# Layer-1 block attention of a two-layer transformer: score banks by kind of key, values by quarters, output weights loaded before the last pair of heads

### Which function is being tuned?

```python
# per sequence; layer 0 (linear attention, int8-range FFN) comes first
x = x + L1_attn(layernorm(x)); x = x + L1_ffn(layernorm(x))

def L1_attn(x):                        # 16 heads of 64, blocks of 64 tokens, 32 blocks
    q, k, v = x @ W.T + b, split in heads
    out_rows  = softmax(q[blocks 0, 31] . k(all) / 8) @ v(all)          # "row" items
    out_local = softmax(q[block n] . k(blocks n-1, n, n+1) / 8) @ v     # 192 keys
    out_gk    = softmax(q[block n] . k(blocks 0, 31) / 8) @ v           # 128 keys
    final = out_local + out_gk; blocks 0 and 31 are replaced by out_rows
    return final @ Wo.T + bo

def L1_ffn(x):                         # activations rounded to 8 bits, ternary weights
    h = bit_linear(x, w1); h = silu(depthwise_conv1d(h)); return bit_linear(h, w2)
```

### What does the change do?

Each score buffer holds the local keys of both blocks in its first bank and the global keys of both in its second; each bank has its own signals from TensorE to VectorE, to ScalarE and back. Values are projected in four quarters of 256 columns, one ahead of pair 0, the others in pairs 0 and 1, 2 and 3, 4 and 5. The fill of each pair is spread so that it ends earlier (divisor 29 for 35). The output weights go to another place and come in eight DMAs once pairs 0 to 3 are done, and between them GpSimd adds the output bias to the residual `xs`, where a one-row matmul added it before. In pair 7 VectorE divides items 0 to 6 and GpSimd 7 to 15. The negated mean of the norm moves from VectorE to ScalarE. The first FFN weights are loaded in pieces in another order.

```diff
 # a1_order
-        out += [("P", "v", 0, t, 0, ND) for t in range(4 * c, 4 * c + 4)]
+        out += [("P", "v", 0, t, 0, ND) for t in range(2 * c, 2 * c + 2)]
...
-                    if p < 4:
-                        todo.append(("P", "v", 1, 4 * p + c))
+                    if p < 6:
+                        todo.append(("P", "v", p // 2 + 1, 4 * (p % 2) + c))
...
-                part((2 * (i % A1_ITEMS) + 1) * n // 35)
+                part(min(n, (2 * (i % A1_ITEMS) + 1) * n // 29))
 # GpSimd
-                g.wait_ge(s_pj, n_proj)
-                g.dma_start(wo[:, :, :], wo_d).then_inc(w_o, 16)
-                g.dma_start(bo, bo_d.rearrange("a (j c) -> a j c", j=ND)).then_inc(s_bo, 16)
+                g.wait_ge(s_av, 4 * NT)
+                g.wait_ge(s_ar, 8)
+                g.wait_ge(s_bo, 16)
+                for j in range(ND):
+                    g.dma_start(wo[:, j:j + 1, :], wo_d[:, j:j + 1, :]).then_inc(w_o, 16)
+                    for ti in (2 * j, 2 * j + 1):
+                        g.tensor_tensor(xs[:, ti, :], xs[:, ti, :], bo[:, :], ALU.add).then_inc(s_xb, 1)
+                    if j == 3:
+                        projections(7)
                 for it in order:
-                    if it[0] == "X" and it[1] == 7 and it[2] < 16:
+                    if it[0] == "X" and it[1] == 7 and it[2] >= A1_OWN:      # A1_OWN = 7
 # TensorE
-                        for j in range(j0, j1):
-                            if kind == "v":
-                                mm = t.matmul(pj[:, n % 2, :], lnT[:, j, 128 * c:128 * (c + 1)],
-                                              wv[:, j, :], start=(j == 0), stop=(j == ND - 1))
+                        if kind == "v":
+                            for y, j in [(x // ND, x % ND) for x in range(2 * j0, 2 * j1)]:
+                                tt = 2 * c + y
+                                mm = t.matmul(pj[:, n % 2, 256 * y:256 * (y + 1)],
+                                              lnT[:, j, 128 * tt:128 * (tt + 1)], wv[:, a % 2, j, :],
+                                              start=(j == 0), stop=(j == ND - 1))
...
-                        t.wait_ge(s_x, item(pr, m) - 1)
-                        for u in range(2):
-                            # local scores of block u, then global scores of block u, one bank each block
+                        scores_free(t, pr, m, 0)          # wait_ge(s_x, 2 * item(pr, m) - 3 + x)
+                        for n in blocks:                  # local scores of both blocks, bank 0
...
+                        mm.then_inc(s_S, 1)
+                        scores_free(t, pr, m, 1)
+                        for n in blocks:                  # global scores of both blocks, bank 1
...
-                        mm = t.matmul(pj[:, n % 2, :], one[:, :], bo[:, 4 * n2:4 * n2 + 4, :],
-                                      start=False, stop=True)
 # ScalarE
-                        s.wait_ge(s_mx, item(pr, m) + 1)
+                        s.wait_ge(s_mx, 2 * item(pr, m) + 1)
                         ... exponentials of the local keys of both blocks, then_inc(s_x, 1)
+                        s.wait_ge(s_mx, 2 * item(pr, m) + 2)
                         ... exponentials of the global keys of both blocks, then_inc(s_x, 1)
 # VectorE
-                        v.wait_ge(s_S, item(pr, m) + 1)
+                        v.wait_ge(s_S, 2 * item(pr, m) + 1)
                         ... maxima of the local keys, now with then_inc(s_mx, 1)
+                        v.wait_ge(s_S, 2 * item(pr, m) + 2)
                         ... maxima of the global keys, then_inc(s_mx, 1)
```

More of the change, by code:

```diff
@@ L791, in _ @@
                     g.dma_start(wqk[:, i, :, :, :], wqk_d[i, :, :, :, :]).then_inc(w_qk[i], 16)
-                g.dma_start(wv[:, :, :], wv_d[0, :, :, :]).then_inc(w_v, 16)
+                for i in range(2):
+                    g.dma_start(wv[:, i, :, :], wv_d[i, :, :, :]).then_inc(w_v[i], 16)
             @blk.sync
@@ L955 @@
 A1_ITEMS = 18
+A1_OWN = 7
 def a1_order():
@@ L1030, in emit_l1attn @@
     freed = [(x, by[:n + 1].count(x)) for n, x in enumerate(by)]
-    n_pre = 24
+    n_pre = 16
     last_qk = [banked[("P", "k", pr, 3)] for pr in range(8)]
-    last_v = [banked[("P", "v", hf, NT - 1)] for hf in range(2)]
+    first_v = banked[("P", "v", 0, 7)]
     n_proj = sum(it[0] == "P" for it in users)
@@ L1037, in item, with scores_free @@
         return A1_ITEMS * pr + (m + 2) % A1_ITEMS
+    def scores_free(e, pr, m, x):
+        if item(pr, m) >= 2:
+            e.wait_ge(s_x, 2 * item(pr, m) - 3 + x)
     with contextlib.ExitStack() as es:
@@ L1055, in emit_l1attn @@
         gv = sb("gv", [128, 512], BF16)
[L1056 to L1060, removed]
+        row = [place(nc, p + f"row{i}", kb, [128, T], BF16) for i, kb in enumerate((104, 108, 32))]
+        rowT = [place(nc, p + f"rowT{i}", kb, [128, T], BF16) for i, kb in enumerate((108, 68, 36))]
+        row, rowT = [row[0]] * 6 + row[1:], [rowT[0]] * 6 + rowT[1:]
+        lx = [place(nc, p + f"lx{i}", kb, [128, D], F32) for i, kb in enumerate((120, 112, 40))]
+        q1c = place(nc, p + "q1c", 44, [128, 2, D], BF16)
+        bo = place(nc, p + "bo", 64, [128, D], F32)
         neg = sb("neg", [128, NT], F32)
@@ L1077, in emit_l1attn @@
         cst, s_bia, s_bo, s_b2 = sem("cst"), sem("bia"), sem("bo"), sem("b2")
+        s_xb = sem("xb")
         w_o = sem("wo")
@@ L1097, in _ @@
             def _(g):
-                g.memset(one[:, :], 1.0)
                 g.memset(N.rstd[:, NT:NT + 1], LN_EPS)
@@ L1104, in _, with projections @@
                 g.wait_ge(s_pj, n_pre)
-                g.dma_start(wv[:, :, :], wv_d[1, :, :, :]).then_inc(w_v, 16)
-                for pr in range(2, 8):
+                g.dma_start(wv[:, 0, :, :], wv_d[2, :, :, :]).then_inc(w_v[0], 16)
+                def projections(pr):
                     g.wait_ge(s_pj, signalled[("P", "k", pr - 2, 3)] + 1)
@@ L1109, in _ @@
                                 wqk_d[pr, :, :, :, :]).then_inc(w_qk[pr % 2], 16)
-                g.wait_ge(s_pj, n_proj)
-                g.dma_start(wo[:, :, :], wo_d).then_inc(w_o, 16)
-                g.dma_start(bo, bo_d.rearrange("a (j c) -> a j c", j=ND)).then_inc(s_bo, 16)
+                for pr in range(2, 7):
+                    projections(pr)
+                    if pr == 4:
+                        g.wait_ge(s_pj, signalled[("P", "v", 1, 7)] + 1)
+                        g.dma_start(wv[:, 1, :, :], wv_d[3, :, :, :]).then_inc(w_v[1], 16)
+                g.wait_ge(s_pj, signalled[("P", "v", 2, 7)] + 1)
+                g.dma_start(bo[:, :], bo_d.broadcast_to([128, D])).then_inc(s_bo, 16)
+                g.wait_ge(s_av, 4 * NT)
[7 more added lines that the diff above has]
+                        projections(7)
                 for it in order:
-                    if it[0] == "X" and it[1] == 7 and it[2] < 16:
+                    if it[0] == "X" and it[1] == 7 and it[2] >= A1_OWN:
                         m, q = it[2], (112 + it[2]) % A1_RING
-                        g.wait_ge(s_rr, m + 1)
-                        for u in range(1 if m == 0 else 0, 2):
+                        g.wait_ge(s_rr, m - A1_OWN + 1)
+                        for u in range(2):
                             lo = 64 if u == 0 else 0
@@ L1138, in _ @@
                         w = 16 * pr + m
-                        if pr == 7:
-                            sp.wait_ge(s_p7, m + 1)
+                        if pr == 7 and m >= A1_OWN:
+                            sp.wait_ge(s_p7, m - A1_OWN + 1)
                         else:
@@ L1170, in _ @@
                                 pj_out(t, n - 2)
-                        for j in range(j0, j1):
-                            if kind == "v":
-                                mm = t.matmul(pj[:, n % 2, :], lnT[:, j, 128 * c:128 * (c + 1)],
-                                              wv[:, j, :], start=(j == 0), stop=(j == ND - 1))
-                            else:
+                        if kind == "v":
[4 more added lines that the diff above has]
+                                              start=(j == 0), stop=(j == ND - 1))
+                        else:
+                            for j in range(j0, j1):
                                 mm = t.matmul(pj[:, n % 2, :], wqk[:, a % 2, int(kind == "k"), j, :],
@@ L1182, in _ @@
                         _, pr, m = it
-                        t.wait_ge(s_x, item(pr, m) - 1)
-                        for u in range(2):
-                            n = 2 * m + u
-                            if n == 0:
-                                continue
+                        blocks = [n for n in (2 * m, 2 * m + 1) if n > 0]
+                        scores_free(t, pr, m, 0)
+                        for n in blocks:
+                            c0 = 192 * (n % 2)
                             for h in range(2):
@@ L1230, in _ @@
                         w, y = 16 * pr + m, m % 2
-                        if m == 0 and pr in (0, 4):
```

(55 more changed lines are left out.)

97 lines of the change are left out of this document (51 added, 46 removed).

### What does the profiler show before the change?

The page is one execution under the profiler, slowest core; times in us unless marked ns, Lnnn a source line. Parts: engine busy times, 40 slices in busy tenths (PEclk is TensorE's granted clock), DMA queues, the critical chain, the costliest instruction groups (busy, mean ns, idle before and its releaser), DMA issues. The chain is left out here.

```text
span 1893.6 us, 31694 instructions; the slowest of 8 cores (1882.2 to 1893.6 us)
## 1 busy us (share of the span) xinstructions
PE 1687.8 (89%) x10544; PEld 756.2 (40%) x10716; DVE 1184.2 (63%) x2063; ACT 881.5 (47%) x1916; POOL 105.6 (6%) x180
## 2 busy tenths in 40 slices
PE   5888899879999999999888888775879999899999
PEld 2333333334444444444433333332334444444444
DVE  3667767674544645426548877884986888884433
ACT  2546555641110011112217777884755887863321
POOL 1000000000000000000000000004620000000000
PEclk9999999989999999999999998996989999999999
DMA  9301122409873698720025666755216222332441
GB/s 230 85 23 57 49 65 60 118 26 230 226 188 99 206 205 251 185 44 1 1 38 92 99 92 100 112 97 101 33 27 202 74 71 78 115 127 71 134 131 47
DMA packets 182940, 198.35 MB, mean 105 GB/s; under 512 B 124288, under 2 KB 157184, under 8 KB 173952
## 3 DMA queue, kind: packets, MB, share of 16 engines
q1 hardware_dynamic: 176096, 163.69, 31.8%
q0 software_dynamic: 6688, 32.64, 10.8%
HBM read 166.01 MB, written 33.55 MB: 105 GB/s over the span
## 5 line engine op out<-in xcount | busy, mean ns | idle before, releaser
L831 PE MATMUL f0R<-lnT,wgu 128*128 128x512 bf16 x1505 | 332.1, 381 | 3.2 <-PEq L281 1.6
L1612 PE MATMUL g1hp<-q1T,t 128*128 128x512 bf16 (+1 forms) x1097 | 228.3, 364 | 14.7 <-DVE g1a L1754 11.6
L831 PEld LDWEIGHTS f0R<-lnT,wgu 128*128 128x128 bf16 x1536 | 150.5, 98 | 183.5 <-issue 4.0
L872 ACT ACTIVATE f0si<-f0R 128x1024 bf16<-128x1024 f32 x48 | 49.1, 1023 | 360.5 <-PE f0R L831 360.5
L1638 PE MATMUL g1hp<-g1t,q1T 128*128 128x512 fp8e4 x896 | 193.6, 379 | 0.0
L1176 PE MATMUL a1pj<-lnT,wqk 128*128 128x512 bf16 x472 | 143.5, 403 | 24.4 <-ACT a1qT L1303 16.0
L916 DVE TENSOR_TENSOR f0hT<-f0si,f0R 128x1024 bf16<-128x1024 bf16 x48 | 58.6, 1221 | 169.3 <-PE f0R L831 169.1
L1612 PEld LDWEIGHTS g1hp<-q1T,t 128*128 128x128 fp8e4 x1120 | 101.2, 98 | 141.0 <-issue 28.8
L1317 ACT ACTIVATE a1pp<-a1S,a1nm 128x192 bf16<-128x192 f32 x248 | 106.7, 430 | 63.8 <-DVE a1nm L1392 58.6
L1638 PEld LDWEIGHTS g1hp<-g1t,q1T 128*128 128x128 bf16 x896 | 87.7, 98 | 105.7
L520 ACT ACTIVATE a0bq<-a0S,a0qb 128x1024 bf16<-128x1024 f32 (+3 forms) x128 | 96.9, 789 | 53.1 <-PE a0S L424 52.7
(11 more groups left out here) (236 smaller groups left out, 2832.5 us busy)
## 6 DMA issues: line engine op xcount, KB each, us to landing
f0wst<-g1w_d SPq DMA_DIRECT2D x48, 1024.0 KB, 6.3
a0wst<-g1w_d SPq DMA_DIRECT2D x32, 512.0 KB, 3.5
q1T<-hs_scr SPq DMA_DIRECT2D x7, 2048.0 KB, 11.4
hs_scr<-g1hsp SPq DMA_DIRECT2D x26, 512.0 KB, 3.2
wgu<-f0wgu_d POOLq DMA_DIRECT2D x24, 512.0 KB, 7.2
xs<-x SPq DMA_DIRECT2D x8, 1024.0 KB, 12.4
t_scr<-f0wt SPq DMA_DIRECT2D x32, 256.0 KB, 4.0
xo<-xs SPq DMA_DIRECT2D x16, 512.0 KB, 10.8
```

The source lines that it names most:

```text
L831: mm = t.matmul(R[:, k % 4, 512 * n2:512 * (n2 + 1)], wgu[:, cc % 3, x, j, :], lnT[:, j, t0 + 512 * n2:t0 + 512 * (n2 + 1)], start=(j == 0 ...
L1612: mm = t.matmul(hc[:, n % 2, a:b], t1[:, c, j, :], q1T[:, j, a:b], start=(j == 0), stop=(j == ND - 1))
```

### How fast was the old version?

| what | value |
|---|---|
| time, median of 3 runs (lowest, highest) | 1896.25 us (1895.34, 1979.54) |
| the profiled execution's own time | 1895.12 us |
| its span, slowest core | 1893.6 us |
| spans of all cores | 1882.2 to 1893.6 us |
| TensorE busy | 1687.8 us (89%) |
| VectorE busy | 1184.2 us (63%) |
| ScalarE busy | 881.5 us (47%) |
| GpSimd busy | 105.6 us (6%) |
| layer-1 attention, front projections | 935 to 987 us of the span |
| pairs 0 to 6 | 987 to 1279 us |
| pair 7 up to the first output projection | 1279 to 1310 us |
| rest of pair 7, output projection, norm, rounding | 1310 to 1421 us |

### What happened to the run time?

Change in run time: +0.79%.

The changed kernel is a little slower. Its ratio to the kernel before is 1.0079, with a 95% interval of 1.0064 to 1.0095: about 15 us more on 1897 us. Its runs took 1909.26, 1913.10 and 1913.22 us; three more, in which the cores of a die got a lower clock, as happens in some executions of either kernel, are left out of the ratio and of all that follows. The profiled execution took 1913.22 us, its slowest core 1911.7 us.

What follows compares the result with a forecast made beforehand. Each stage has its own limit: TensorE in the front, short waits between TensorE, VectorE and ScalarE in pairs 0 to 6, transpose waits before the output projection. Savings of 11, 3, 6 and 4 us sum to 24: 1872 us, range 1856 to 1887.

Steps and rivals of the forecast that it cites:

- the case against: Pairs 4 to 6: GpSimd's additions and loads slow VectorE and transposes, narrower value matmuls cost more; 1908 us, no chance given.
- The last pair: Before the first output projection: earlier weight loads and VectorE dividing seven items cut 31 us to about 20, 11 saved.
- The front: Front projections: a quarter of value work, about 14 us, moves to pairs 4 and 5; 11 us return, 3 saved.
- Signals by bank: All pairs: ScalarE begins after the first of two reductions instead of waiting for the second; 6 us saved.
- The tail: From the first output projection on: the 32 bias matmuls go, nearer 7 us pipelined, of which 4 us are kept.

### Why was the prediction right or wrong?

The prediction was 1872 us, range 1856 to 1887; the kernel stands at about 1912. That is within 2% of the kernel before, to which the prediction gave 0.82, but on the side where it did not look for it. The wrong step is the price of moving the output bias from TensorE to GpSimd. The sum counted only what leaving TensorE saves, 4 us, had no term for GpSimd's sixteen additions, with no reason given, and kept their effect on VectorE for the case against. They cost 31 to 36 us.

**The main cause.** GpSimd's sixteen additions of 128x1024 f32, 2.35 us each or 37.6 us in all, hold up VectorE's multiplications of bf16 probabilities in SBUF by the reciprocal sums (usually 0.27 us) for nearly as long as they run, in the pairs where VectorE, ScalarE and TensorE follow each other closely. The changed trace has two multiplications of 20.1 and 20.7 us, and pair 4 takes 83 us for 40 to 42 us. The additions alone, put into the kernel before in place of the bias matmuls, made it 36 us slower (ratio 1.0188); the changed kernel without them was 31 us faster than with them (0.9917 for 1.0079), and with the bias matmuls back in their place it still stood at 0.9928, 14 us faster than the kernel before.

**The case against** was named: GpSimd's additions and loads slow VectorE's short operations and the transposes in pairs 4 to 6, the narrower value matmuls cost more than they free, then 1908 us. It had the right engines and the right stretch, but no chance of its own, and its time lay outside the stated range. That 1908 is close to the 1912 us measured is partly luck: it was not worked out, and it included the narrower matmuls, which cost nothing that shows. The kernel without the additions has them too, and the front, whose value matmuls are all of this form, got shorter by the whole 14 us.

**The last pair.** Said: the 31 us from the start of the last pair to the first output projection become 20, since the output weights no longer land beside the transposes; 11 us saved. Measured: 30.1 to 18.5 us on core 0, 27.2 to 18.1 us on core 4. Right. The waits for transposes in it fell from 12.9 to 0 us on core 0 and from 9.1 to 0.3 us on core 4, though the early loading and VectorE's part in the division were not tried apart.

**The front.** Said: a quarter of the value projections, 14 us, leaves the stage ahead of the pairs, and 11 us come back in pairs 4 and 5. The front fell by 13.9 and 13.4 us on cores 0 and 4. In the changed kernel with its bias by matmul again, pair 4 took 46.1 and 43.6 us on cores 0 and 4 (42.1 and 39.5 before), pairs 5 and 6 took 82.8 and 81.2 us (78.3 and 81.4 before): 8.5 and 3.9 us came back (8.0 us by the medians of the eight cores), spaced weight loads included. Right in direction; some 5 to 10 us were kept where 3 were counted.

**Signals by bank.** Said: as ScalarE may begin after the first of VectorE's two reductions, 6 us over all pairs. They weren't tried alone. Pairs 0 to 3, whose matmul work is the same, took 176.4 us before by the median of the eight cores and 178.3 us with the bias by matmul (171.9 and 186.6 us on core 2, the slowest of that run): no gain shows on balance. Pair 0 got shorter (45.5 to 42.6 us) and pair 1 longer (43.2 to 48.5 us). ScalarE's wait for the maxima in pairs 0 to 3 did shrink, from a median of 38.0 us before to 22.0 us in the changed kernel, but its wait for transposes grew from 1.8 to 18.8 us. With the projections spread over the whole pair, as before the change, the wait for the maxima was 30.8 us, so more than half of the shrinking came with the earlier end of the projections and not with the signals. What the signals alone are worth stays open. What the prediction did not look at is that more loads now fall among the transposes.

**The tail.** Said: 4 us for the bias matmuls that go. Measured were 7.0 and 6.6 us on cores 0 and 4 from the first output projection to the first FFN matmul, of which 4 us are these matmuls (with them back it took 107.3 us, without any bias 103.4 us). Taken out of the kernel before they gave 2.3 and 1.7 us. The rest of the 7 us was not tried apart.

Without the bias additions, and with the matmuls kept, the sum would have been 1876 us by its own terms; 1881 us were measured. By the medians of the eight cores the front gave 13.6 us, pair 7 10.0 and the tail 2.6, while pairs 4 to 6 took 8.0 and pairs 0 to 3 took 1.9 us; the slowest core, on which the time rests, lost 14.7 us in pairs 0 to 3. So what is missing lies mostly in pairs 0 to 3.

### What carries over to other kernels?

An idle GpSimd is not free room: before moving a wide operation there, ask which VectorE instructions run beside it, and if they are bf16 multiplications from SBUF to SBUF as here, count nearly GpSimd's whole duration as VectorE's loss (37.6 us of additions cost 31 to 36 us). Spacing such operations out saved about a third in the pairs concerned and 5 of 31 us in the whole; leaving 4 us of matmul on TensorE saved it all. Placing them where VectorE works from PSUM suggests itself, since its reductions and moves out of PSUM kept their length beside an addition, but no run tried it. And compare minimum, median and maximum of an instruction's group, since a mean of 443 ns beside a median of 269 hid two standstills of 20 us. Look at more than one core as well, since the same kernel spent 175.2 to 189.5 us in the same four pairs on different cores. A load that used to fall between two phases of transposes is likewise worth a look when the order of work changes.

### What did the runs show of the hardware?

- How long one VectorE instruction is held is not fixed by the length of one GpSimd instruction. With the additions put into the kernel before, a multiplication passed after each addition of 2.3 us in one run of eight (eight multiplications, six of them near 2.4 us), and in the next run of eight on the same core a single multiplication took 18.3 us. In the changed kernel even the 0.57 us in which GpSimd issued a weight load between two additions let nothing through, and its second long multiplication is recorded from 0.48 us before the first addition, while a load was being issued; with the loads and no additions the longest multiplication was 0.34 us. The Trainium skill, page "SBUF — State Buffer", section "Who interferes with whom", says that whoever issues first gets the ports that VectorE and GpSimd share "for the whole instruction"; that something blocks fully agrees with these traces, but these waits span eight instructions, and there the measurement decides. Which of the two ways comes when was not tried.
- The granted clock falls to its lower level, 1.2 GHz, in TensorE's standstill: on core 4 of the changed kernel it is 1.00 from 1170 to 1175, in which TensorE stops, and 0.50 from 1180 to 1196 and again from 1220 to 1240, where TensorE is at rest from 1171.8 to 1190.4 and from 1212.5 to 1232.4. Pair 4 took 36.9 us more on that core than without the additions, for two multiplications of 20.1 and 20.7 us, so no cost beyond the length of the standstill shows.
- Transposes between SBUF tiles took 9.1 us to land, median of seven, while two 512 KB loads were under way, where 2.8 us is the median of the kernel. With one of the two loads taken out and no additions in either kernel, that pair took 44.7 us for 49.0 us, medians of the eight cores.
